# First stage of an attention-and-transformer kernel: a later weight load, a spread ahead of a sum, fewer dummy matmuls, one GpSimd power moved

**Profiler page.** One profiled execution on the slowest core, in us unless ns is written; L12 is line 12 of the kernel. 1 busy time (PEld: TensorE's weight loads), 2 busy tenths in 40 slices (PEclk: granted clock), 3 DMA queues, 4 the chain that ended last, 5 costly groups with the idle time before them and its releaser, 6 DMA issues.

```text
span 474.3 us, 14858 instructions; the slowest of 8 cores (470.9 to 474.3 us)
## 1 busy us (share of the span) xinstructions
PE 441.7 (93%) x5321; PEld 369.1 (78%) x5321; DVE 417.5 (88%) x958; ACT 398.7 (84%) x746; POOL 315.0 (66%) x349
## 2 busy tenths in 40 slices
PE   7586789999999999999999999999999999999985
PEld 6265468878888877988888888798888788888874
DVE  2778899999999999999999999999999999999543
ACT  2670568999899998999998899998999999989951
POOL 2474478877856977586797487788479767655500
PEclk8969899999999999999999999999999999999997
DMA  7404212615431535133337024235216302311300
GB/s 189 156 1 139 52 52 69 173 46 150 116 80 27 161 93 172 48 92 77 97 92 219 20 74 130 84 101 172 52 42 171 87 19 69 93 44 39 91 3 22
DMA packets 22456, 42.84 MB, mean 90 GB/s; under 512 B 4976, under 2 KB 8176, under 8 KB 21744
## 3 DMA queue, kind: packets, MB, share of 16 engines
q1 hardware_dynamic: 22384, 41.90, 31.6%
HBM read 17.65 MB, written 0.26 MB: 38 GB/s over the span
## 4 chain that ended last, share of the span: by engine, by line
PE 41%; DVE 23%; issue 15%; ACT 13%; POOL 5%; DMA 1%; DVEq 0%; SPq 0%; POOLq 0%; ACTq 0%
PE b_proj L609 5%; PE b_pv L633 5%; PE b_sim L582 4%; PE b_c L649 4%; DVE ropes L1094 3%; PE b_o L609 3%; PE b_proj L673 3%; DVE mx L1118 3%; DVE XS L1166 2%; DVE ropec L1093 2%; DVE x1s L1143 2%; ACT sq L771 2%; DVE rsq_x L1106 2%; PE b_o L673 2%; PE b_c L609 2%
## 5 line engine op out<-in xcount | busy, mean ns | idle before, releaser
L909 POOL TENSOR_TENSOR qn<-ropec,ropes 128x512 f32<-128x512 f32 x96 | 121.9, 1285 | 6.5 <-DVE ropes L1094 5.7
L914 POOL TENSOR_TENSOR qn<-qn,rinv 128x512 f32<-128x512 f32 x96 | 98.3, 1046 | 10.1 <-DVE rinv L972 8.7
L1100 DVE TENSOR_REDUCE ss<-sq 128x8 f32<-128x512 f32 x96 | 63.3, 679 | 4.4 <-ACT sq L771 4.2
L933 POOL TENSOR_TENSOR xs_lo<-XS,xs_hi 128x128 fp32r<-128x128 f32 x24 | 11.1, 462 | 70.1 <-ACT xs_hi L766 70.1
L859 POOL TENSOR_TENSOR wqkv_lo<-wqkv,wqkv_hi 128x512 fp32r<-128x512 f32 x36 | 46.1, 1287 | 11.8 <-ACT wqkv_hi L731 11.8
L582 PE MATMUL b_sim<-kpair,qT 128*32 128x128 f32 x1536 | 51.4, 274 | 2.0 <-issue 1.9
L633 PE MATMUL b_pv<-vpair,PT 128*32 128x130 f32 x1536 | 52.5, 276 | 0.1
L633 PEld LDWEIGHTS b_pv<-vpair,PT 128*32 128x32 f32 x1536 | 39.6, 108 | 12.5 <-issue 12.4
L582 PEld LDWEIGHTS b_sim<-kpair,qT 128*32 128x32 f32 x1536 | 40.8, 109 | 6.6 <-issue 6.3
L649 PE MATMUL b_c<-OT,wo 128*128 128x128 f32 x352 | 44.4, 279 | 0.1
L649 PEld LDWEIGHTS b_c<-OT,wo 128*128 128x128 f32 x352 | 41.0, 191 | 3.9 <-ACT OT L815 3.9
(11 more groups left out here) (194 smaller groups left out, 1219.2 us busy)
## 6 DMA issues: line engine op xcount, KB each, us to landing
vpair<-Vt SPq DMA_DIRECT2D x144, 130.0 KB, 2.4
wqkv<-Wqkv SPq DMA_DIRECT2D x5, 1536.0 KB, 6.7
vpair<-Vt SPq DMA_DIRECT2D x72, 65.0 KB, 2.1
wo<-Wo SPq DMA_DIRECT2D x6, 512.0 KB, 3.7
w<-W SPq DMA_DIRECT2D x6, 341.0 KB, 4.6
wqkv<-Wqkv SPq DMA_DIRECT2D x2, 768.0 KB, 9.1
w<-W SPq DMA_DIRECT2D x6, 192.0 KB, 4.8
Pr<-w_out SPq DMA_DIRECT2D x1, 512.0 KB, 11.9
```

The costliest lines, as they stand in the source:

```text
L909: pool.tensor_tensor(qn[:, c, :], ropec[:, n, :], ropes[:, n, :], ALU.add).then_inc(rope_added.sem, 1)
L914: pool.tensor_tensor(heads8(qn[:, c, :]), heads8(qn[:, c, :]), rinv[:, 8 * c:8 * c + 8].unsqueeze(2).broadcast_to([P, 8, DH]), ALU.mult).t ...
L1100: dve.tensor_reduce(ss[:, 8 * c:8 * c + 8], heads8(sq[:, c % 2, :]), AX.X, ALU.add).then_inc(summed.sem, 1)
```

**Timings so far.**

| what | value |
|---|---|
| time, median of 3 runs | 476.39 us (476.37 to 477.52) |
| the profiled execution | 476.17 us |
| its span, slowest core | 474.3 us (all cores 470.9 to 474.3) |
| busy share of the span | PE 93%, DVE 88%, ACT 84%, POOL 66% |
| granted PE clock, 0 to 6, 6 to 12, 12 to 24 us | 1.00, 0.72, 0.92 |
| granted PE clock, 24 to 33, 33 to 47, 47 to 56 us | 0.54, 1.00, 1.00 |
| wqkv, each half of 768 KB: issue to landing | 9.1 us (median of 2) |
| x, 256 KB: issue to landing | 3.4 us |
| wqkv, first half and second half issued at | 2.23 us and 2.75 us |
| ACT starts to read wqkv at | 17.88 us |

**Reference program.**

```python
def reference(x, w, w_out, Wqkv, ...):
    x = x + linear_attention(layernorm(x), w, w_out)
    return x + six_layers(layernorm(x), Wqkv, ...)

def linear_attention(x, w, w_out):            # 16 heads of 8 channels
    q, k, v = split(x @ w.T, 3)
    k = exp(k * 8 ** -0.5) + 1e-6
    q = softmax(q * 8 ** -0.5) / cumsum(k over tokens)
    carry = cumsum over tokens of k[:, None] * v[None, :]
    return (sum over l of q[l] * carry[l, :]) @ w_out

def six_layers(x, Wqkv, ...):                 # 16 heads of 64, windows of 32 tokens
    for i in range(6):
        x = x + windowed_attention(shift_tokens(x) @ Wqkv[i], ...) @ Wo[i]
        x = x + feed_forward(layernorm(shift_tokens(x)), W1[i], W2[i], ...)
    return x
```

**Change tried.** The sync engine waits for the attention's weights w before it issues the projection weights and all later loads. On PE, spread m + 4 is issued ahead of the sum of step m instead of behind it; the six dummy matmuls ahead of the first transposes back to channels are gone; the transposes of the second group go into `b_tr[1]` instead of `b_proj[1]`. On GpSimd, the power of the third group runs behind the low part of unit 0's input instead of ahead of it, and PE waits explicitly for the sums taken out of a bank before it projects into it.

```diff
-        NORMED = (b_tr[1], b_proj[1], b_tr[0])
+        NORMED = (b_tr[1], b_tr[1], b_tr[0])
...
             half = CHUNKS * 512 // 2
+            sp.wait_ge(la_w_loaded, 16)
             sp.dma_start(wqkv[:, 0:half], Wqkv[0, :, 0:half]).then_inc(w0_half_loaded, 16)
...
             for m in range(LH - 1):
+                if m + len(SPREAD) < LH:
+                    spread(m + len(SPREAD))
                 need_z(pe, m)
                 for g in range(len(GROUPS)):
                     mm = add_parts(m, g)
                 mm.then_inc(la_summed, 1)
-                if m + len(SPREAD) < LH:
-                    spread(m + len(SPREAD))
...
-            keep_warm(6)
             rows_to_channels(0)
...
                 emptied(pe, BEFORE[fill])
+                if BEFORE[fill] is None and bank(*fill) in LA_OUT:
+                    pe.wait_ge(la_added, LA_OUT.index(bank(*fill)) + 1)
...
-            for g, (b, t, n) in enumerate(GROUPS):
+            for g, (b, t, n) in enumerate(GROUPS[:-1]):
                 invert_deviations(2 + g, NT * b + t, n)
...
                 steps[kind](unit, part)
+                if (kind, unit) == ("xl", 0):
+                    b, t, n = GROUPS[-1]
+                    invert_deviations(1 + len(GROUPS), NT * b + t, n)
```

**Estimate beforehand.** The path to the first projection was taken to bound the gain, the six layers behind it passing it on; 2.2, 2.2 and 1.4 us sum to 5.8, 5.6 kept, giving 470.8 us, range 468.0 to 474.0.

**Outcome.** Change in run time: -1.6%.

| what | before | after |
|---|---|---|
| time, median of 4 runs | 476.47 us (476.37 to 477.52) | 468.92 us (468.50 to 470.62) |
| ratio after / before | | 0.9843, 95% interval 0.9815 to 0.9871 |
| the profiled execution, and its span on the slowest core | 476.17 us, 474.3 us | 468.91 us, 467.0 us |
| span of the median core | 471.8 us | 466.4 us |
| first projection starts, slowest core and median core | 47.38, 45.03 us | 40.09, 39.54 us |

The kernel became 7.5 us faster. All of it is won before the first projection: that projection moves by 7.3 us on the latest core (by 7.6 us from the core of the page before to the core of the page after, 47.38 to 39.78 us) and by 5.5 us on the median core, and the spans shrink by 7.3 and 5.4 us.

A forecast was written before the change was run, and what follows sets the result against it.

The forecast's parts named there:

- these three places: Ahead of the first projection: load of w about 2.2 us, VectorE's waits for spreads about 2.2, dummies and power about 1.4.
- The load of w: At the start: loaded alone, w lands near 5.5 us, the dummies end about 8.5 us, the chain gains about 2.2 us.
- The spreads: VectorE's waits of 1.86 and 0.90 us for spreads 4 and 5 mostly go with the spread ahead: about 2.2 us.
- the discount: At the spreads: of 2.76 us of waits only about 2.2 counted, as PE's clock is 0.54 and spread 6 may be late.
- Dummies and power: Before the first projection: six dummies (1.50 us) and the last power (0.73 us) leave the path, gaining about 1.4 us.
- ScalarE's copies then bound the start: Start of the first projection: with dummies and power gone, ScalarE's copies set it, for a gain of about 1.4 us.
- The way to the other side: Projection weights, issued 3 to 4 us later, land too late, GpSimd's splits start late: about 478 us; slower given 0.04.
- 5.6 of 5.8 us: Whole kernel: the three gains sum to 5.8 us, of which 5.6 was kept as reaching the end: 470.8 us.
- the thought: Behind the first 50 us the six layers run as one pipeline, so the first projection's gain reaches the end nearly whole.

**Why the prediction was right, and where it was too small.**

**The cause.** The first 40 us of this kernel are one chain, and the change takes three delays out of it. On the slowest core they measured 2.9 us (the weights w came late, and dummy matmuls stood behind them), 3.2 us (VectorE waited for spreads, PE's copies of v over the heads, that stood behind sums on PE) and 1.5 us (dummies and a power directly ahead of the first projection). That is 7.6 us at the first projection, 7.3 us in the span and 7.5 us in the time. Undone one at a time they cost about 2.9, 3.3 and 1.8 us. The prediction named these three places, said that they add and that the pipeline behind them passes the gain on, and gave 470.8 us; the kernel took 468.92 us, near the lower end of its range of 468.0 to 474.0 us. Two of its terms were too small.

**The load of w: 2.2 us forecast, 2.9 us measured.** The step that failed was that the dummies behind w's transposes would end at about 8.5 us. w landed at about 6.1 us (4.4 us from issue to landing, against 6.47), somewhat later than the 5.5 us forecast, but PE had hardly idled, stayed at the full clock, and was through the dummies at 7.7 us, before the normalised x was there at 8.1 us. Before, PE had idled 2.5 us, the granted clock was 0.72 at 6 to 12 us, and the same dummies took 1.92 instead of 1.06 us. The term was sized with their slow duration, and so were the transposes of x behind them (1.06 us before, 0.66 us after). The Trainium skill, in "TensorE: Matmul & The Clock Gate", Part 1, tells that an idle PE falls to half of its rate; the trace agrees, with the dummies of one kernel at 1.91 us on a core that had idled 3.89 us and 1.06 us on one that had idled 0.49 us.

The forecast also read this term as if every core paid it. It is a matter of the slow cores: w took 4.73 to 7.38 us over the eight, and with the wait for w alone taken out, ScalarE's copy of the normalised x came at 8.44 to 11.15 us, against 8.01 to 9.16 us in the changed kernel. The median core gained 0.9 us by it. The time is that of the slowest core, so the time gained nearly all. That w is held up by loads issued after it is what the undoing shows: w took 4.0 to 6.7 us over the cores with the wait alone taken out, 4.0 to 4.8 us in the changed kernel. The Trainium skill, in "DMA: Bandwidth & Descriptors", Queues, rings and completion order, tells that each DMA engine consumes the descriptors of one queue in their order, but that a later one may finish its write before an earlier one; of single descriptors no run here shows the order. Whether the core's own later loads or those of the other cores hold w up was not tried; the wait changes both.

**The spreads: 2.2 us forecast, 3.2 us measured.** The step that failed was the discount: PE runs at a clock of 0.54 there, so spread 6 might come late. No spread came late. With the spread ahead of the sum, PE does it in the time in which it would wait for GpSimd's product, 0.4 to 1.5 us before VectorE wants it, and on the core of the page the low clock ended earlier too (0.75 at 24 to 28 us and 1.00 at 28 to 33 us, against 0.50 and 0.56). Both waits, 1.86 and 0.90 us, went whole. The other 0.4 us, by the timelines, is VectorE's: each of the two products now begins 0.08 us before the operation ahead of it ends, the last four products take 0.03 us less each, and the multiplications by q at the end of the stretch take 1.70 instead of 1.82 us. The forecast also took the low clock for a risk to the new order, while it was most of what made the waits of the old one. With the old order and PE kept at the full clock by 13 more dummies the stretch from the first product to the first sum took 17.4 us, at the low clock 19.8 us; with the new order it took 16.3 us at the full clock and 16.8 us where the clock was low until 7 us into it. The new order is worth 3 us against the old one's low clock and 1.1 us at the full one; how much of the 3 us is that the clock also rose sooner in the new order, is not shown.

**Dummies and power: 1.4 us forecast, 1.52 us measured.** The size holds, on all eight cores: the transpose gains 1.1 us by the dummies, and the low part of the input 0.4 us more because the third group's power no longer stands ahead of it. The reading that ScalarE's copies then bound the start holds only nearly: they are done at 38.98 us, but GpSimd is still busy with the power of the second group, and begins the low part directly behind it, at 39.18 us. The same order stands on all eight cores.

**The way to the other side did not come.** The forecast feared that projection weights issued 4 us later would land after ScalarE wants them. They were issued at 6.17 and 6.54 us; one half took 6.5 us and the other 8.0 us, instead of 9.1 each. So both had landed by 14.5 us at the latest, and ScalarE began on them at 15.0 us; on no core does the profile show it waiting for them. The margin is 0.5 us or more.

**The end.** 5.6 of 5.8 us were to reach it. Of the 7.6 us on the page's core 7.3 us did, so the thought holds. On the way 0.7 us were lost and 0.4 us came back: from the first projection to the first scores that core took 15.66 us, before 14.96 us. The loss fits the clock, which was 0.50 from 47 to 53 us there and low for a shorter time before (0.54 at 56 to 59 us, 0.89 at 59 to 62 us); this was read from the traces and not tested.

**What to carry to other kernels.**

This kernel's start is a chain almost without slack, so each wait on it counted nearly in full. Where a start looks like that, hold back large loads until the small one that the chain needs is there, and put work whose input is ready ahead of work that still waits on an in-order engine. Read every core before pricing a load: the time is the slowest core's, and a gain can lie in its lateness alone. Where PE has idled, price what follows it at the low clock, and where the change takes the idling away, price it again at the full one. Here an order that left slack for the low clock did more than dummies that tried to hold the full one.

**What the runs showed of the hardware.**

The clock after the same idleness is not the same on every core. In the changed kernel PE idles 3.6 us for the softmax on cores 0 and 1 alike; core 0 was granted 1.00 at 20 to 24 us and core 1 0.50. In the changed kernel core 0 is the only one of the eight that kept 1.00 there; filling the gap with 13 dummies, under the old order, kept six of eight at 1.00. As the slowest core sets the time, one that falls is enough.

VectorE and GpSimd slow each other in one place of this kernel, and it is the one that begins second that takes longer. VectorE multiplies a 128x512 tile beside a GpSimd subtraction. Before, GpSimd began first, on seven of the eight cores (timeline of core 2):

```profile
38.11 1.27 POOL L859 TENSOR_TENSOR wqkv_lo<-wqkv,wqkv_hi 128x512 fp32r<-128x512 f32 x1
...
38.59 1.33 DVE L1032 TENSOR_TENSOR OT<-qT,qn 128x512 f32<-128x512 f32 x1
...
40.56 0.49 DVE L1032 TENSOR_TENSOR OT<-qT,qn 128x128 f32<-128x128 f32 x2
```

After, VectorE began first, and the subtraction took 1.73 us, which cost nothing, as GpSimd idled behind it. But VectorE's next two multiplications then ran beside the rest of the subtraction and took 0.85 us instead of 0.49, so VectorE won 0.12 us in all:

```profile
32.65 0.85 DVE L1037 TENSOR_TENSOR OT<-qT,qn 128x512 f32<-128x512 f32 x1
...
32.90 1.73 POOL L861 TENSOR_TENSOR wqkv_lo<-wqkv,wqkv_hi 128x512 fp32r<-128x512 f32 x1
...
34.13 0.85 DVE L1037 TENSOR_TENSOR OT<-qT,qn 128x128 f32<-128x128 f32 x2
```

On core 0 of the kernel before VectorE began first too, by 0.10 us: there it took 0.70 us, GpSimd's subtraction 1.73 us and the next two multiplications 0.84 us.
